# Softmax sums of the last three items taken by DVE, nine first fillers on a zeroed tile, and rebuilt orders

## The edit

For items 6, 7 and 8, layer 1's four exponentials of a unit no longer carry `accum_out`; one `tensor_reduce` of DVE over the four blocks writes the four sums. ACT waits for it before it overwrites the block two units later, and DVE waits for it before the reciprocal. Layers 2 and 3 of these items, and all layers of items 0 to 5, keep the accumulator. The first fillers read a tile that DVE sets to zero in place of the identity that POOL makes, and their number is fixed at 9. The scheduler's tasks are given the new costs and dependences, its priorities (`LEAN`, `PAIR_LEAN`) have new values, and the orders and the numbers of fillers follow from them.

```diff
+def sums_by_dve(q):
+    return STREAM[q] >= NS
...
-IDENT_READY = 1600
+FIRST_FILLERS = 9
-LEAN = [[1513265, 4656678, 173881], ...
+LEAN = [[2628330, 6876396, 2265005], ...
-PAIR_LEAN = [1245610, -3436, 1408674, ...
+PAIR_LEAN = [1817771, -21218, 2535394, ...
...
-                task("act", name(1), 1172 + 4 * 93, me("dve"))
+                task("act", name(1), 1172 if sums_by_dve(q) else 1172 + 4 * 93, me("dve"))
+                if sums_by_dve(q):
+                    task("dve", name(2), 600, me("act", 1))
...
-            n = int((start - IDENT_READY) / (2 * IDLE_PRODUCT))
+            n = FIRST_FILLERS
...
-                    pe.wait_ge(ident_ready, 1)
-                eye = ident_b if k else ident
+                    pe.wait_ge(blank_ready, 1)
+                eye = ident_b if k else blank
...
+                    if sums_by_dve(q) and layer == 1 and u > 1:
+                        act.wait_ge(heads_summed[s], u - 1)
+                    if sums_by_dve(q) and layer > 1:
+                        act.wait_ge(heads_summed[s], 2 * n)
...
                         e = prob[s][u % 2][:, h, :]
+                        if sums_by_dve(q):
+                            last = act.activation(e, e, ACT.Exp, bias=mtop[s][u % 2][:, h:h + 1])
+                            continue
                         last = act.activation(e, e, ACT.Exp, bias=mtop[s][u % 2][:, h:h + 1],
                                               accum_out=zsum1[s][:, u // 2, HU * (u % 2) + h:HU * (u % 2) + h + 1])
...
+                dve.memset(blank[:], 0.0).then_inc(blank_ready, 1)
                 dve.wait_ge(ident_ready, 1)
...
+                if kind == "X" and phase == 2 and layer == 1:
+                    dve.wait_ge(prob_ready[s], nth(q, u, graphs=2, each=1))
+                    dve.tensor_reduce(zsum1[s][:, u // 2, HU * (u % 2):HU * (u % 2 + 1)], prob[s][u % 2][:, 0:HU, :],
+                                      AX.X, ALU.add).then_inc(heads_summed[s], 1)
...
                 if kind == "A" and layer == 1:
+                    if sums_by_dve(q):
+                        dve.wait_ge(heads_summed[s], 2 * u + 2)
                     settle(dve.reciprocal(rz[s][:], zsum1[s][:, u, :]))
```

More of the change, by code:

```diff
@@ L111 @@
 IDLE_PRODUCT = 213
-IDENT_READY = 1600
-LEAN = [[1513265, 4656678, 173881], [16253, -13034, 2244641], [-1367378, 2152529, 2588646], [-1797917, 882177, 36488], [607023, -1428411, -2147343], [629068, -2124745, 1911906], [3590359, 1646090, -778489], [-673060, 2050164, 367366], [-669447, 1013920, 369190]]
-PAIR_LEAN = [1245610, -3436, 1408674, -2018956, -2771778, 1233468, 1088886, -1244905]
+FIRST_FILLERS = 9
+LEAN = [[2628330, 6876396, 2265005], [174972, 3128717, 3205538], [1770123, 2979307, 4823911], [-1920031, 669079, 907745], [1043601, -1389888, -6449366], [1065169, -2592213, 341743], [4068599, 3547047, -20908], [3009452, 6092181, 1492064], [-5907, 1721190, 1485851]]
+PAIR_LEAN = [1817771, -21218, 2535394, -1120597, -2631834, 2894156, 2133368, -911939]
 LOADS = (["wT_0", "wih_0", "wih_1", "wih_2", "xT_0", "vectors", "whh_0", "whh_1", "whh_2", "x_0", "adj_0", "xT_1", "x_1", "adj_1", "wT_1", "wT_2", "bias1"]
@@ L326, in tasks @@
             elif kind == "X" and layer == 1:
-                task("act", part, 478, me("pe"))
+                task("act", part, 478, me("pe"), *([att("dve", (1, "X", u - 2), 2)] if sums_by_dve(q) and u > 1 else []))
                 task("dve", part, 600, me("act"))
                 drain[b] = me("act")
-                task("act", name(1), 1172 + 4 * 93, me("dve"))
+                task("act", name(1), 1172 if sums_by_dve(q) else 1172 + 4 * 93, me("dve"))
+                if sums_by_dve(q):
+                    task("dve", name(2), 600, me("act", 1))
             elif kind == "X":
-                task("act", part, cost(50, 107), me("pe"))
+                task("act", part, cost(50, 107), me("pe"), *([att("dve", X1, 2)] if sums_by_dve(q) else []))
                 task("dve", part, cost(70, 135), me("act"))
@@ L342, in tasks @@
             elif layer == 1:
-                task("dve", part, 1520 if u < n - 1 else 1900 if n == 1 else 1790, me("pe"), *([of("pool", "more0", q)] if u else [of("act", "apply0", q)]))
+                task("dve", part, 1520 if u < n - 1 else 1900 if n == 1 else 1790, me("pe"), *([of("pool", "more0", q)] if u else [of("act", "apply0", q)]),
+                     *([att("dve", (1, "X", 2 * u + 1), 2, lag=0)] if sums_by_dve(q) else []))
                 drain[b] = of("dve", *part, lag=LAT - 900 if u < n - 1 else LAT - 1175)
@@ L485, in graph_layers @@
         ident = sb("ident", [P, P])
+        blank = sb("blank", [P, P])
         ident_b = sb("ident_b", [P, P], BF16)
@@ L562, in graph_layers @@
         raw_pT = {1: as_weights(prob[1][1]), 2: as_weights(result[0]), 3: as_weights(result[1])}
-        ident_ready = sem("ident_ready")
+        ident_ready, blank_ready = sem("ident_ready"), sem("blank_ready")
         dve_wrote, pool_wrote = sem("dve_wrote"), sem("pool_wrote")
@@ L582, in graph_layers @@
             sems(n, NSTR) for n in ("att_filled", "xT_hi_ready", "parts_ready", "mtop_ready", "summed", "prob_ready"))
+        heads_summed = {s: sem(f"heads_summed_{s}") for s in range(NS, NSTR)}
         exp_ready, less_ready, y0_ready, added, normed, stored = (
@@ L1317, in attend @@
                     dve.tensor_reduce(mtop[s][u % 2][:, 0:w], prob[s][u % 2][:, 0:w, :], AX.X, ALU.max, negate=True).then_inc(mtop_ready[s], 1)
-                if kind == "X" and phase == 2:
+                if kind == "X" and phase == 2 and layer == 1:
+                    dve.wait_ge(prob_ready[s], nth(q, u, graphs=2, each=1))
+                    dve.tensor_reduce(zsum1[s][:, u // 2, HU * (u % 2):HU * (u % 2 + 1)], prob[s][u % 2][:, 0:HU, :],
+                                      AX.X, ALU.add).then_inc(heads_summed[s], 1)
+                elif kind == "X" and phase == 2:
                     dve.wait_ge(summed[s], nth(q, layer - 2, each=2))
```

## What the kernel has to compute

```python
# layer 0: three GRU steps over the adjacency; layers 1-3: graph attention; each with residual and layernorm
x = _layernorm(x + _L0_gnn_ref(...))
# layer 1, 8 heads of 32 columns
h = (x @ proj_kernel + proj_bias).reshape(b, n, H, C_HEAD)
lf = jnp.einsum('bnhc,hc->bnh', h, attn_fst)
ls = jnp.einsum('bnhc,hc->bnh', h, attn_snd)
logit = jax.nn.leaky_relu(lf[:, :, None, :] + ls[:, None, :, :], negative_slope=0.2)
logit = jnp.where(G[..., None] == 1, logit, NEG_INF)
attn = jax.nn.softmax(logit, axis=2)
out = jnp.einsum('bijh,bjhc->bihc', attn, h)
# layers 2 and 3: the same with one head; layer 2 ends in an elu
```

## Baseline

| | |
|---|---|
| median of 3 runs | 416.77 us (416.64 to 457.43) |
| profiled execution | 416.77 us, span of its slowest core 415.0 us, cores 412.4 to 415.0 us |
| busy: PE, PEld | 404.0 (97%), 381.9 (92%) |
| busy: ACT, DVE, POOL | 274.8 (66%), 264.8 (64%), 178.3 (43%) |
| chain that ended last | PE 94%, DVE 2%, DMA 2%, issue 1% |

### One profiled run, no edit

The page is one execution under the profiler, slowest core; times in us unless marked ns, Lnnn a source line. Parts: engine busy times, 40 slices in busy tenths (PEclk is TensorE's granted clock), DMA queues, the critical chain, the costliest instruction groups (busy, mean ns, idle before and its releaser), DMA issues.

```text
span 415.0 us, 10091 instructions; the slowest of 8 cores (412.4 to 415.0 us)
## 1 busy us (share of the span) xinstructions
PE 404.0 (97%) x3708; PEld 381.9 (92%) x3708; DVE 264.8 (64%) x676; ACT 274.8 (66%) x792; POOL 178.3 (43%) x425
## 2 busy tenths in 40 slices
PE   7999999999999999999999999999999999999993
PEld 6999999999999999999999999999999998889992
DVE  3776434765665667686646766774576567758873
ACT  2354424346788856757768866458775969999783
POOL 1052315233428244835524444651554413616665
PEclk9999999999999999999999999999999999999997
DMA  6830000110100000220000000000000000000002
GB/s 182 261 130 2 2 0 2 39 27 12 55 2 1 2 2 21 62 67 9 2 25 2 2 2 0 27 2 2 2 0 28 2 0 2 3 2 2 3 2 101
DMA packets 6815, 11.26 MB, mean 27 GB/s; under 512 B 880, under 2 KB 2288, under 8 KB 6768
## 3 DMA queue, kind: packets, MB, share of 16 engines
q1 hardware_dynamic: 6768, 10.63, 8.3%
HBM read 8.53 MB, written 2.10 MB: 26 GB/s over the span
## 4 chain that ended last, share of the span: by engine, by line
PE 94%; DVE 2%; DMA 2%; issue 1%; SPq 0%; POOL 0%; POOLq 0%; ACT 0%; DVEq 0%
PE gates_rz L789 11%; PE gates_rz L791 11%; PE gates_rz L790 11%; PE gates_ih L789 6%; PE gates_ih L790 5%; PE gates_ih L791 5%; PE node_bank L865 5%; PE node_bank L847 5%; PE att_bank L807 5%; PE att_bank L1002 3%; PE att_bank L1027 3%; PE att_bank L789 3%; PE att_bank L791 2%; PE att_bank L790 2%; PE node_bank L917 2%; PE att_bank L949 2%
## 5 line engine op out<-in xcount | busy, mean ns | idle before, releaser
L709 POOL TENSOR_TENSOR hn<-h_feat,tr 128x256 f32<-128x256 f32 x48 | 36.1, 752 | 70.9 <-ACT tr L1078 70.5
L789 PE MATMUL gates_rz<-h_hi,whh_hi 128*128 128x256 f32 x192 | 57.6, 300 | 0.5 <-issue 0.5
L789 PE MATMUL gates_rz<-u_hi,wc_hi 128*128 128x256 f32 x192 | 56.6, 295 | 0.0
L791 PE MATMUL gates_rz<-u_hi,wc_lo 128*128 128x256 f32 x192 | 53.7, 279 | 0.0
L791 PE MATMUL gates_rz<-h_hi,whh_lo 128*128 128x256 f32 x192 | 53.6, 279 | 0.0
L790 PE MATMUL gates_rz<-u_lo,wc_hi 128*128 128x256 f32 x192 | 53.6, 279 | 0.0
L790 PE MATMUL gates_rz<-h_lo,whh_hi 128*128 128x256 f32 x192 | 53.6, 279 | 0.0
L1107 ACT ACTIVATE prob<-prob,mtop 128x128 f32<-128x128 f32 x128 | 49.6, 392 | 2.8 <-DVE mtop L1317 2.7
L1251 DVE SCALAR_TENSOR_TENSOR hn<-tr,hn 128x256 f32<-128x256 f32 x48 | 22.8, 476 | 40.3 <-ACT hn L1073 40.2
L1067 ACT ACTIVATE tr<-gates_rz,half_b 128x256 f32<-128x256 f32 x48 | 22.7, 473 | 36.2 <-PE gates_rz L791 35.0
L789 PEld LDWEIGHTS gates_rz<-h_hi,whh_hi 128*128 128x128 f32 x192 | 36.2, 188 | 1.6 <-issue 1.6
(11 more groups left out here) (243 smaller groups left out, 1329.9 us busy)
## 6 DMA issues: line engine op xcount, KB each, us to landing
h_feat<-in_xT SPq DMA_DIRECT2D x8, 256.0 KB, 4.5
x_in<-in_x SPq DMA_DIRECT2D x8, 256.0 KB, 5.6
out<-result SPq DMA_DIRECT2D x7, 256.0 KB, 2.0
adj_in<-in_adj SPq DMA_DIRECT2D x8, 128.0 KB, 5.8
y<-in_wT SPq DMA_DIRECT2D x2, 256.0 KB, 5.6
xn<-in_wih SPq DMA_DIRECT2D x2, 256.0 KB, 5.0
y<-in_whh SPq DMA_DIRECT2D x2, 256.0 KB, 7.0
below<-in_wih SPq DMA_DIRECT2D x1, 256.0 KB, 3.9
```

Source lines behind the costliest of these rows:

```text
L709: pool.tensor_tensor(dd[c][:], h_feat[r][:, c, :], nn[c][:], ALU.subtract).then_inc(d_ready[c], 1)
L789: pe.matmul(o, w_hi, x_hi, start=start, stop=False, skip_group_check=True)
L791: return pe.matmul(o, w_lo, x_hi, start=False, stop=stop, skip_group_check=True)
```

## Expected

PE bounds up to about 350 us, ACT from 350 to 380, then the chain through layers 2 and 3 of items 7 and 8; 416.8 - 3.1 (sums) - 0.2 = 413.5 us, 8 times in 10 between 410.3 and 417.0.

## Timing with the edit

Slower: a run takes 4.8% more time than it did.

The changed kernel takes 436.51 us (435.91 to 437.01, 4 runs) against 416.72 us: a ratio of 1.0475, with a 95% interval of 1.0458 to 1.0491. It is slower by 20 us.

A forecast was written before the change was run, and what follows sets the result against it.

The forecast's parts named there:

- The start, priced at 0 to 0.5 us of gain: PE's first waits, 1.5 us for the identity and 1.2 us for the first weights: earlier fillers gain 0 to 0.5 us.
- The sums, forecast 3.1 us of gain: Layer 1, last three items: 32 accumulator reads (6.1 us) leave ACT, DVE gains 5.4 us of reduces; half, 3.1 us, gained.
- DVE has the room: From 350 to 380 us: DVE idles about 9 us of the 30, enough for 8 added reduces, 5.4 us.
- a way to 419 us: Reduces delay DVE's maxima and splits; DVE becomes the bound, 5.4 us added, little back; no chance of its own given.
- The rebuilt orders, put at 2 us either way: New orders of the work: worth 2 us either way, estimated from the idle time left on DVE.

## Looking back

### Why the prediction was wrong

The main cause is TensorE's granted clock, brought down by the new start. The nine first fillers (products without a use, ahead of the first weights) start at 1.0 us and fill most or all of the time until the first weights land at about 5 us. PE then runs on with little or no gap and is at the higher of its two levels by 4 to 7 us, and from 10 to 172 us the clock granted is 0.81 on all eight cores. With only the old start put back the changed kernel took 415.6 us, all cores at 0.994 to 0.998; with only the new start the old kernel took 437.3 us, all cores at 0.922 to 0.928. So the start costs 20.9 us, and everything else in the change together brings about 1 us.

- *The start, priced at 0 to 0.5 us of gain: this step failed.* The prediction said that earlier fillers cannot bring the load of the first weights forward, and stopped there; the granted clock stood in no term of its sum and in no rival. What it says of the load is true. It left out that the idle time before the load also bears on the clock. Before, PE stood idle there for about 1 us on most cores, and the first 8 products took 3.75 us on core 3; after, core 3 had no idle time and took 2.39 us. The third group of 8 products began there at 9.2 us in place of 11.6; this gain of 2.4 us at the start is already set off in the 20.9 us.
- *How the cause was isolated.* Nine fillers on the identity in place of the zeroed tile took 436.7 us; five on the zeroed tile, which leave 0.8 to 1.9 us idle, took 415.4 us; nine on the zeroed tile with an idle time of 2.5 to 3.5 us forced behind them took 418.3 and 418.5 us where no core fell. The data of the fillers and their number by itself are out; what the slow kernels share is a start with little or no gap. This is a matter of how often, not of a switch. Without the gap some cores fell in all 9 executions of the three such kernels, 64 of 72 cores; with a gap in 15 of 74 executions, the kernel before among them, mostly one or two pairs of cores.
- *The level and the reach of the drop.* In the Trainium skill, "TensorE: Matmul & The Clock Gate", Part 1, a peak-current limiter takes a die to 13/16 of 2.4 GHz once three of its cores run dense matmuls, and holds it while the load lasts. The level agrees, 0.81. Three things differ here, and the measurement decides: the kernel before runs PE 97% busy on eight cores at 0.994 to 0.998; the drop ends at 172 us with PE busy without a pause on either side; and it takes pairs of cores, not whole dies. The same place says that operands of all zeros don't trip the limiter. That is no protection here: the drop came with zeroed fillers as well, behind which stand products on real data.
- *The full price of the lower clock.* 162 us at 0.81 would be 30 us of full clock; 20.9 us were lost. The gate products took 9 to 11% longer in their records (305 to 331 ns, mean, in place of 279 to 300 ns), and PE got through 13% fewer products from 50 to 150 us, less than the clock fell. Which part of PE's time doesn't follow the clock was not measured.
- *The sums, forecast 3.1 us of gain: right in direction, too large.* Taking them back to ACT with the old start and all orders kept raised the ratio to the kernel before from 0.9979 to 1.0022, so they bring 1.8 us. ACT was spared 32 reads of 190 ns as predicted, 6.1 us; but DVE went from 7.52 to 9.68 us busy in the 10 us from 350 us on. The prediction said that DVE has the room, from its idle time before the change, and named DVE as the bound only as a way to 419 us. DVE became as full as ACT; the gain shrank and did not turn into a loss.
- *The rebuilt orders, put at 2 us either way: no gain.* With the old start and ACT's sums the new orders gave a ratio of 1.0022, 0.9 us slower than before. In the profiled executions the last exponential of layer 1 starts 1.6 us sooner than before (373.7 against 375.3 us), and from there to the end of the span there are 41.7 us in place of 39.7: the later layers gave the gain back. These orders were made for costs with the sums on DVE, so this isn't their price on their own.

The terms, each the difference of two measured kernels, come to 416.7 + 0.9 - 1.8 + 20.9 = 436.7 us, measured 436.5. They were taken along one path from the kernel before to the changed one, so this sum had to come out; it is no proof of its own.

What stays open is how the start brings the drop, and why it ends at 172 us. In every kernel with a gap most cores also reached the higher level later, and no run separates the two. Neither sorts single cores. Core 5 of the kernel before was idle for 0.49 us, rose at about 6 us and kept its clock; core 1 of the changed kernel was idle for 0.40 us and fell. With nine fillers on the identity, in one execution cores 2, 3, 6 and 7 fell and the others didn't, though their fillers and first products ran alike. The forced gap also moved all products 3 us later against the loads. No run staggered the cores or varied the load of the first 10 us.

### What to carry to other kernels

Before closing an idle gap at the start of an all-core kernel, look at the granted clock row of every core after it, over several executions, not only at the waits: here a gap of about 1 us ahead of the first real products kept 20 us. When time is lost evenly over a long stretch with PE as busy as before, compare counts of products per stretch and the clock before any theory on orders. Moving work off a full engine pays less as the receiver fills up, so add the new work to the receiver's busy time in the same stretch before pricing the gain: here DVE, idle for 9 of 30 us, took on 5.3 us, and of the 6.1 us taken off ACT the kernel gained 1.8.

### What the runs showed of the hardware

- The drop comes in pairs of cores (0 and 1, 2 and 3, 4 and 5, 6 and 7), within one die too: 434 us beside 413 us in the same execution of the same program. With the old start and the sums back on ACT, one execution had all eight cores down, with mean clocks of 0.863 to 0.929 and spans of 435 to 459 us. In one of the kernel before, cores 4 to 7 had means of 0.811 to 0.830 and spans of 469 to 476 us.
- With the gapless start the clock fell between 9 and 12 us and was back by 174 us on every core that fell in the three profiled executions, with the old orders as with the new. On core 3 of the changed kernel there is a dip to 0.55 from 64 to 68 us on its way; not every core has it.
- At 0.81 the six kinds of product into `gates_rz` take 305 to 331 ns in place of 279 to 300 ns (mean, between 20 and 160 us).
- The granted clock row reads 1.00 in the first microseconds also where 8 products of 128x256 take 3.75 us. Behind the forced gap it showed the lower level as 0.50 on five cores and went on reading 1.00 on the other three, core 3 with its 3.78 us for 8 products among them. The rate of the products is the safer sign.
- A sum over 128x512 on DVE costs as much as the maximum over it, 672 against 675 ns; the accumulator's read costs ACT 184 to 234 ns for each exponential.
